# Scores and weighted sums issued in pairs of units, and key parts stored once

**Profile.** The page is one execution under the profiler, slowest core; times in us unless marked ns, Lnnn a source line. Parts: engine busy times, 40 slices in busy tenths (PEclk is TensorE's granted clock), DMA queues, the critical chain, the costliest instruction groups (busy, mean ns, idle before and its releaser), DMA issues. The chain is left out here.

```text
span 1483.8 us, 25737 instructions
## 1 busy us (share of the span) xinstructions
PE 1351.4 (91%) x9838; PEld 961.4 (65%) x9838; DVE 1051.1 (71%) x1921; ACT 833.3 (56%) x1176; POOL 385.2 (26%) x461
## 2 busy tenths in 40 slices
PE   3999999999999999999999799999899999767774
PEld 3747648548457467476484488888688888645552
DVE  4487596686785876976866667556556666569985
ACT  3494693783963945937838733433233333248875
POOL 1030232121211301321220124112122121237765
PEclk9999999999999999999999899999999999898875
DMA  7844916808628448269089383353523525100000
GB/s 213 280 184 140 329 56 209 328 5 282 252 62 305 171 119 316 104 198 330 10 260 308 102 212 91 86 139 96 127 75 79 144 74 133 58 1 8 15 8 28
DMA packets 118490, 220.26 MB, mean 148 GB/s; under 512 B 44168, under 2 KB 86352, under 8 KB 116336
## 3 DMA queue, kind: packets, MB, share of 16 engines
q1 hardware_dynamic: 117456, 216.21, 46.7%
q0 software_dynamic: 928, 2.62, 0.6%
HBM read 150.35 MB, written 68.45 MB: 147 GB/s over the span
## 5 line engine op out<-in xcount | busy, mean ns | idle before, releaser
L827 ACT ACTIVATE probs<-ps 128x1024 f32<-128x1024 f32 (+1 forms) x416 | 413.9, 1027 | 33.0 <-PE ps L695 33.0
L942 DVE TENSOR_SCALAR probs<-probs,prob_max 128x1024 f32<-128x1024 f32 (+1 forms) x416 | 335.8, 821 | 71.4 <-ACT probs L827 65.7
L712 PE MATMUL ps<-probs,vaug 128*32 128x256 f32 (+1 forms) x3328 | 264.2, 391 | 8.9 <-DVE probs L942 8.3
L695 PEld LDWEIGHTS ps<-qstk,kstk 64*128 64x128 f32 (+1 forms) x1664 | 120.1, 180 | 166.4 <-ACT probs L827 116.3
L695 PE MATMUL ps<-qstk,kstk 64*128 64x256 f32 (+1 forms) x1664 | 205.5, 327 | 3.8 <-ACT probs L827 2.8
L1224 ACT CAST h_hi<-hw 128x512 fp32r<-128x512 f32 x96 | 59.5, 620 | 205.1 <-DVE hw L1312 205.1
L1308 DVE TENSOR_TENSOR hu<-sg,wb 128x512 f32<-128x512 f32 x96 | 91.9, 958 | 85.3 <-ACT sg L1222 84.9
L1122 PE MATMUL ps<-xnT,whi_g 128*128 128x512 f32 x384 | 123.8, 404 | 13.7 <-POOL wlo_d L1356 7.4
L784 ACT ACTIVATE ek<-ps 128x256 f32<-128x256 f32 (+1 forms) x104 | 39.7, 382 | 159.1 <-PE ps L615 159.1
L1122 PE MATMUL ps<-xnT,whi_u 128*128 128x512 f32 x384 | 122.3, 400 | 6.0 <-DVE hw L1312 6.0
L1314 DVE TENSOR_TENSOR h_lo<-hw,h_hi 128x512 fp32r<-128x512 f32 x96 | 67.5, 703 | 65.9 <-ACT h_hi L1224 65.9
(11 more groups left out here) (234 smaller groups left out, 2658.5 us busy)
## 6 DMA issues: line engine op xcount, KB each, us to landing
kstk<-kparts SPq DMA_DIRECT2D x16, 3202.0 KB, 11.9
kparts<-kpart SPq DMA_DIRECT2D x64, 400.5 KB, 5.6
kparts<-kpart SPq DMA_DIRECT2D x64, 400.0 KB, 5.9
wb<-wT_rows SPq DMA_DIRECT2D x34, 384.0 KB, 5.4
ctxT_raw<-ctxT SPq DMA_DIRECT2D x16, 800.5 KB, 7.4
ctx<-ctx SPq DMA_DIRECT2D x8, 1536.0 KB
wb<-wT_rows SPq DMA_DIRECT2D x34, 256.0 KB, 5.1
qstk<-qparts SPq DMA_DIRECT2D x16, 512.0 KB, 4.6
```

The lines of the kernel that those rows point to most:

```text
L695: mm = pe.matmul(ps[0:n, c:c + S], kstk[rows, h // 2, t * P:t * P + n], qstk[rows, h // 2, :], start=True, stop=True)
L712: mm = pe.matmul(ps[32 * j:32 * j + 32, c:c + S], vaug[0:n, t, h * VW:h * VW + 32], probs[0:n, u % PROBS, COL[j]:COL[j] + S], start=(t == ...
L827: act.activation(probs[0:n, u % PROBS, :], ps[0:n, c:c + 2 * BANK], ACT.Exp).then_inc(exp_done, 1)
L942: dve.tensor_scalar(probs[0:n, u % PROBS, :], probs[0:n, u % PROBS, :], PROB_MIN, w["prob_max"][0:n, c:c + 1], ALU.max, ALU.min).then_inc( ...
```

**Starting point.**

| what | value |
|---|---|
| time, median of 3 (lowest to highest) | 1482.06 us (1481.11 to 1482.65) |
| profiled execution: own time, span | 1485.79 us, 1483.8 us |
| TensorE matmul, weight load busy over the span | 1351.4 us (91%), 961.4 us (65%) |
| VectorE, ScalarE busy over the span | 1051.1 us (71%), 833.3 us (56%) |
| mean granted TensorE clock | 0.965 |
| stretch 370 to 400 us (scores' half of one sequence): TensorE, ScalarE, VectorE busy | 29.64, 26.81, 21.47 of 30.00 us, granted clock 1.00 |
| same stretch: DMA share, rate | 0.88, 323 GB/s |
| line of the scores (L695): idle time before it put down to a transfer | 2.4 us, 2 times, for `qstk` |
| line of the exponential (L827): count, busy, idle before it put down to L695 | 416, 413.9 us, 33.0 us |

**Task.**

```python
q = proj(hs, Wq, bq, S)                                   # 16 heads of 16, S = 256
k, v = proj(at, Wk, bk, T), proj(at, Wv, bv, T)           # T = 1601
scores = jnp.clip(jnp.einsum('bhsd,bhtd->bhst', q, k) / scale, -50.0, 50.0)
scores = jnp.where(attend, scores, -10000.0)
probs = jax.nn.softmax(jnp.clip(scores, -50.0, 50.0), axis=-1)
ctx = jnp.einsum('bhst,bhtd->bhsd', probs, v)
...
def body(acc, operand):                                   # once for each of 32 experts
    e, wg, wu, wd = operand
    w_e = jnp.sum(jnp.where(sel == e, rw, jnp.zeros_like(rw)), axis=-1)
    h = jax.nn.silu(x @ wg) * (x @ wu)
    return (acc + h @ wd * w_e[:, None], None)
```

**Modification.** TensorE takes the units of the scores' half two at a time: scores, scores, then two weightings, in place of scores and weighting in turn; the two early key projections of the next sequence follow each other. The key parts are written to DRAM once instead of twice, and the doubling is done by the load that stacks them, now two loads for each half. In the experts the loops over groups are unrolled on all five engines (the same edit on ScalarE, VectorE and GpSimd is left out below), and TensorE's wait for the second zeroing of the accumulators stands behind the first gate and up products of the second half instead of ahead of them.

```diff
@@ -539,15 +539,15 @@
                         sp.wait_ge(klo_done, b * 4 + half * 2 + q + 1)
                         for i in range(PARTS):
                             for r in range(2):
-                                sp.dma_start(kparts_dram[half, r, :, i, :, c:c + n].rearrange("e x t -> x e t"),
-                                             kpart[i][r * WIDE:(r + 1) * WIDE, c:c + n].bitcast(F32).unsqueeze(1)
-                                             .to_broadcast([WIDE, PARTS, n])).then_inc(kpart_out, 16)
+                                sp.dma_start(kparts_dram[half, r, i, :, c:c + n],
+                                             kpart[i][r * WIDE:(r + 1) * WIDE, c:c + n].bitcast(F32)).then_inc(kpart_out, 16)
 
                 def stack_keys(b, half):
                     sp.wait_ge(kpart_out, b * 256 + 128 * half + 128)
-                    sp.dma_start(kstk[:, half * HPAIRS:(half + 1) * HPAIRS, 0:T].bitcast(F32),
-                                 kparts_dram[half].rearrange("r e i (d m) t -> (r e i d) m t", m=HPAIRS)
-                                 ).then_inc(kstk_in[half], 16)
+                    for r in range(2):
+                        sp.dma_start(kstk[r * SROWS:(r + 1) * SROWS, half * HPAIRS:(half + 1) * HPAIRS, 0:T].bitcast(F32),
+                                     kparts_dram[half, r].rearrange("i (d m) t -> (i d) m t", m=HPAIRS).unsqueeze(0)
+                                     .to_broadcast([PARTS, PARTS * HD, HPAIRS, T])).then_inc(kstk_in[half], 16)
 
                 def stack_queries(b):
                     sp.wait_ge(qlo_done, b + 1)
@@ -679,9 +679,9 @@
                     half, t, g = u // UH, u % UH // 2, u % 2
                     if u == 0:
                         pe.wait_ge(qstk_in, b * 32 + 32)
-                        pe.wait_ge(kstk_in[0], b * 16 + 16)
+                        pe.wait_ge(kstk_in[0], b * 32 + 32)
                     if u == UH:
-                        pe.wait_ge(kstk_in[1], b * 16 + 16)
+                        pe.wait_ge(kstk_in[1], b * 32 + 32)
                     if u < 2:
                         for s in (2 * u, 2 * u + 1):
                             pe.wait_ge(bank_free[s], (b + 1) * PER[s])
@@ -745,11 +745,12 @@
                     summary(b, NT - 2)
                     scores(b, 1)
                     summary(b, NT - 1)
-                    for u in range(2, UNITS + LAG):
+                    for u in range(2, UNITS + LAG, 2):
                         if u < UNITS:
                             scores(b, u)
-                        if u >= LAG:
-                            weighted(b, u - LAG)
+                            scores(b, u + 1)
+                        for v in range(max(u - LAG, 0), min(u - LAG + 2, UNITS)):
+                            weighted(b, v)
                         if u == 4:
                             pe.wait_ge(kc_copied, b + 1)
                             for kt in range(KT):
@@ -764,8 +765,9 @@
                                     mm = pe.matmul(bank(7)[:, i * P:(i + 1) * P], kcT[:, kt, i * P:(i + 1) * P],
                                                    w["wv1"][:, kt, i * P:(i + 1) * P], start=(kt == 0), stop=(kt == KT - 1))
                             mm.then_inc(kv_ready, 1)
-                        if b + 1 < B and UNITS <= u < UNITS + EARLY:
-                            keys(b + 1, u - UNITS)
+                        if b + 1 < B and u == UNITS:
+                            for i in range(EARLY):
+                                keys(b + 1, i)
 
             @block.scalar
             def _(act):
@@ -1109,7 +1111,7 @@
                             sp.dma_start(wT_dram[E:2 * E, 2 * S:4 * S], wT[:, :]).then_inc(w["wT_out"], 16)
                             sp.wait_ge(w["wT_out"], 16 * (B - 1))
                 for half in range(2):
-                    with sp.Fori(0 if half else SEAM, GROUPS // 2) as q:
+                    for q in range(0 if half else SEAM, GROUPS // 2):
                         for p in range(2):
                             group(half * GROUPS + 2 * q + p, (2 * q + p + 1) % GROUPS,
                                   (half * GROUPS + 2 * q + p + 1) % (2 * GROUPS), p)
@@ -1169,6 +1171,8 @@
                         for s, (j, k) in enumerate(STEPS):
                             n = group * PAIR + s
                             up_step(half, n, p, j, k)
+                            if n == GROUPS * PAIR:
+                                pe.wait_ge(zeroed, 2)
                             if s:
                                 down_step(n, p, *STEPS[s - 1])
                             elif first and q == 0 and p == 0:
@@ -1184,10 +1188,9 @@
                     pair(0, q, True)
                 for half in range(2):
                     if half:
-                        pe.wait_ge(zeroed, 2)
                         pe.wait_ge(xr_half, 64)
                         pe.wait_ge(w["r_low"], B)
-                    with pe.Fori(0 if half else SEAM, GROUPS // 2) as q:
+                    for q in range(0 if half else SEAM, GROUPS // 2):
                         pair(half, q, False)
                     down_step((half + 1) * GROUPS * len(STEPS), 1, *STEPS[-1]).then_inc(acc_ready, 1)
                     if half == 0:
...
@@ -2011,7 +2014,7 @@
 
 
 def program(nc, a, out, stop=None):
-    kparts_dram = nc.dram_tensor("kparts", [2, 2, PARTS, PARTS, WIDE, T], F32).ap()
+    kparts_dram = nc.dram_tensor("kparts", [2, 2, PARTS, WIDE, T], F32).ap()
     qparts_dram = nc.dram_tensor("qparts", [2, 2, PARTS, PARTS, WIDE, S], F32).ap()
     wT_dram = nc.dram_tensor("wT_rows", [2 * E, 2 * BLK], F32).ap()
     x1_dram = nc.dram_tensor("x1", [B, S, D], F32).ap()
```

More of the change, by code:

```diff
@@ L1237, in _ @@
                 for half in range(2):
-                    with act.Fori(0 if half else SEAM, GROUPS // 2) as q:
+                    for q in range(0 if half else SEAM, GROUPS // 2):
                         pair(half, q, False)
@@ L1335, in _ @@
                         dve.tensor_scalar(w["b2_bc"][:, :], w["b2_bc"][:, :], w["tanh_g"][:, 3:4], None, ALU.mult)
-                    with dve.Fori(0 if half else SEAM, GROUPS // 2) as q:
+                    for q in range(0 if half else SEAM, GROUPS // 2):
                         pair(half, q, False)
@@ L1382, in _ @@
                 for half in range(2):
-                    with pool.Fori(0 if half else SEAM, GROUPS // 2) as q:
+                    for q in range(0 if half else SEAM, GROUPS // 2):
                         pair(half, q, False)
```

**Outcome.** The edit cost 92.9% of the run time.

The kernel took 2861.42 us (median of 4 runs, 2842.07 to 2874.24) where the kernel before took 1482.36 us in the same comparison: 1.929 times as long, 95% interval 1.916 to 1.943. The profiled execution has a span of 2847.5 us at a mean granted TensorE clock of 0.74. The forecast was 1499 us, with a range of 1482 to 1514.

A forecast was written before the change was run, and what follows sets the result against it. TensorE was taken to set the pace in the scores' half, with a new loop bounding each pair. Loop +26, better-hidden products -4, experts' seam -5, unrolling and single key write zero: +17 us, 1499 us, range 1482 to 1514.

The forecast's parts named there:

- the single key write at zero: Key parts written to DRAM once instead of twice: 0 us, since the scores waited for no key transfer.
- Its rival for the other side: Scores' half: shorter loop, fewer TensorE switches, ScalarE at 0.92 us; -27 us, 1450 us with the experts' seam; faster 0.20.
- a loop of 2.16 us: Scores' half, once per pair: second exponential waits for a weighting behind the second scores; 0.15 to 0.16 us more, +26 us.
- 0.64 + 0.03: Last part of each pair's loop in the scores' half: weighting 0.64 us, handing over some 0.03 us.
- -4 for products that hide better: kcT and kv products put between units in the scores' half hide better in the new gaps: -4 us.
- 21 of 26 pairs in a sequence: Scores' half: pairs taken to slow from 2.00 us, over 8 sequences at 0.153 us each: +26 us.
- the pairs which VectorE had paced at 2.34 us: Scores' half: some five pairs of 26, where VectorE also merges heads, left as they are at 2.34 us.
- The seam of the experts: Between the experts' halves: a gate and an up product run during TensorE's 6.2 us wait for zeroing, -5 us.

**Why the prediction was wrong.**

**The main cause.** The kernel went from 1482.36 to 2861.42 us because the new load of the stacked keys has a leading dimension of 2, the repeat, ahead of its 32 rows. With the key edits alone put into the old kernel it took 2849.62 us; with the whole change, but the same bytes loaded by four transfers of 32 rows for each half of the keys, 1515.71 us. So the form of that load costs 2861.42 - 1515.71 = 1345.7 us (from two comparisons, in which the kernel before took 1482.36 and 1483.16 us). It isn't the repeated reading: the four loads read every byte twice as well and landed after 14.1 us, and a kernel that read two real copies through a leading dimension of 2 took 2950.04 us. In 80 us of one such wait of TensorE (620 to 700 us of the trace) the 16 DMA engines were busy by 0.15 to 0.18 and moved 35 to 42 GB/s; before the change they were busy by 0.88, at 309 GB/s, from the issue of the key load to that of the query stack. The Trainium skill, "DMA: Bandwidth & Descriptors", section "Rules for kernel authors", states it as a rule: an outermost dimension of size c below 16, such as "a leading zero-stride broadcast of c copies", confines the whole transfer to at most c engines. The runs agree with that rule in all three forms of the load: with a leading dimension of 2, repeat or real copies, two packets of the load are under way at once for 90% or more of its time, and with loads of 128 or 32 rows it is 15 to 17 for most of the time. That two packets are two engines is inferred from this and from the share (2 of 16 is 0.125), not read from a count of engines.

**Where the time went.** A half of the stacked keys took a median of 106.5 us from its issue to its last packet where it had taken 11.3. Over the 16 halves that is 1664.5 us, 1346.8 more than the 317.7 of the kernel with four loads. For TensorE it shows as 16 waits, 704.0 + 587.0 = 1291.0 us, up to 93.7 us each. Half of them are named after the query stack, which nobody changed: in the sequence looked at, its eight writes to DRAM took 91.5 us to issue behind the key load, 5.3 us before. The others are the second half of the keys. The span is 2847.5 - 1517.5 = 1330.0 us longer than that of the kernel with four loads, 39 us more than the waits. TensorE's busy time grew by 1388.0 - 1331.1 = 56.9 us, and its other idle time shrank by 17.9. Much of the longer busy time would be the start after each wait: TensorE comes out of it at a granted clock of 0.50, the level of 1.2 GHz, having done nothing for up to 93.7 us. The rows of the trace after show it (start, length, then line):

```profile
713.64 0.79 PE L695 MATMUL ps<-qstk,kstk 64*128 64x256 f32 x4 [93.69 <-DMA qstk<-qparts]
714.37 2.08 PE L655 MATMUL ps<-ctx,phi 128*128 128x257 f32 x4
716.38 0.79 PE L695 MATMUL ps<-qstk,kstk 64*128 64x256 f32 x4
```

The four score matmuls take 0.79 us there and 0.50 at the full clock. The three lines that run right after the waits (scores, weighting and the products of `ctx` with `phi`) are busy 58.9 us longer than with four loads. How much of that is the clock was not measured by itself.

**The step that failed: "the single key write at zero".** The prediction saw that no engine had waited for the keys, and took it that halving the writes could gain nothing. Nothing speaks against that: with four loads for each half, all that the change has beside the paired order moved the time by 2.5 us, within the spread of the runs. But it looked at the bytes and at the wait of the old load only, and never asked whether the new load, now in another form, would still take 12 us; it took 106. A wait of zero before the change bounds what a faster transfer can gain, not what a slower one can lose. Its rival for the other side was a faster kernel; a slow load was not among the cases, and the range ended at 1514.

**The paired order: mechanism right, size too small.** The prediction put a loop of 2.16 us on each pair of units where a pair had taken 2.00: the second exponential of a pair waits for a weighting that TensorE issues only behind the second scores, and those wait for the exponential before. The trace after shows the loop with both waits, 0.34 us each, at 2.28 us: 1.08 from the exponential to the scores that wait for it, 0.43 until the weighting starts, 0.77 until the exponential goes on. The term that was too small is the last, put at 0.64 + 0.03. With the paired order alone the kernel took 1518.25 us where it had taken 1483.16, +35.1 us; the prediction had +26 for the loop and -4 for products that hide better, +22. A second error went the other way: 21 of 26 pairs in a sequence were taken to be at 2.00 us, but by the starts of the exponentials before the change only 133 of 200 periods, some 17 of the 25 in a sequence, were at 2.05 us or less. With 21 pairs at 2.28 the loop would have made 21 x 8 x 0.28 = +47 us. The -4 was not measured by itself. That the pairs which VectorE had paced at 2.34 us would not get slower held: they take 2.28 us now.

**The other case, a faster kernel.** The prediction's rival was that pairing saves TensorE switches between scores and weighting, so that ScalarE runs at its own 0.92 us for each exponential. It is half there: the second exponential of a pair and the first of the next start 0.92 us apart (1.94 us for the two, the later one lasting 1.02), but then ScalarE waits 0.34 us for the buffer, once in each pair.

**The seam of the experts.** Between the two halves of the experts TensorE had waited 6.2 us for the zeroing of the accumulators; moving that wait behind a gate and an up product was put at -5 us. The wait went from 6.2 to 3.1 us, so that -3 is the better figure. It would fit the 2.5 us by which the whole change with four loads is below the paired order alone (1515.71 and 1518.25 us), in which the unrolled loops and the single write are contained too; the runs of the two overlap, so the 2.5 us are not clear of noise.

**What to carry to other kernels.**

When an edit changes the form of a transfer, look at the outermost dimension of its source before its bytes: repeat a block by several transfers of many rows, not by a leading dimension of 2. A transfer that nobody waits for has slack only up to the point at which it hides, and what is queued behind it shares its fate, so the wait may carry another tensor's name. And when two stages are issued in pairs over a ring of buffers, see which buffer the second of the pair waits for: with 4 buffers and a lag of 3 it is one that is freed only behind that pair's own scores.

**What the runs showed of the hardware beyond what was expected.**

- A 3.2 MB load in the slow form made later transfers of the same queue slow to issue: three of four pairs of 128 KB writes took 26 to 30 us where they had taken 1.3 to 1.4, and the first pair 8.7.
- A leading dimension of 2 was as slow over two real copies as over a repeat of one: a median of 106.2 against 103.9 us from the issue to the last packet of 3.2 MB, with two packets under way at once in both. The kernel with two copies took 100 us longer in all, and 71.5 us of that lie between the loads, where it writes twice the bytes.
